# Router logits with 512 tokens moving, and attention rows from rounded halves, in the dense chunks of layer 0

### Which function is being tuned?

```python
# layer 0 attention (B=4, S=77 context rows)
agg = sum over the 13 chosen delays of softmax weight * v rolled by the delay
x = x + tanh(g_xattn[0]) * (agg @ Wo + bo)
# layer 0 feed-forward: E=8 experts, top 2, and a shared expert
h = layernorm(x)
logits = h @ router_weight.T                   # 8 columns, beside 2 of the shared gate
top_v, top_i = top_k(softmax(logits), 2)
shared = (silu(h @ shared_gate_w.T) * (h @ shared_up_w.T)) @ shared_down_w.T
out = experts(h) weighted by top_v / sum(top_v) + sigmoid(h @ shared_expert_gate_w.T) * shared
x = x + tanh(g_ffn[0]) * out
```

### What does the change do?

The logits of a chunk are made transposed (10 x 512): the router weights are stationary and 512 tokens move, six products instead of 24. ScalarE copies them to SBUF, and four transposes bring them back to token rows in bank 1. The attention matrix and vwo0 are split into rounded halves and multiplied as three products. shift_mt and its halves have one buffer each, so the load of chunk c+1 waits until the halves of chunk c exist. The buffers over, reach and reached now share lgT, and zero_row is dropped for zrow. vwo0 is split at the end of the first stage.

```diff
@@ first stage, end of ScalarE's and of VectorE's program
+                    act.wait_ge(vwo_out, B + 1)
+                    act.activation(vwo0_hi[:], vwo0[:], ACT.Copy).then_inc(v0_split, 1)
...
+                    dve.wait_ge(v0_split, 1)
+                    dve.tensor_tensor(vwo0_lo[:], vwo0[:], vwo0_hi[:].bitcast(F32), ALU.subtract)
@@ buffers
-            mt = sb("shift_mt", [S + 1, 2, CHUNK], at=two)
+            mt = sb("shift_mt", [S + 1, CHUNK], at=two)
+            mt_hi = sb("shift_hi", [S + 1, CHUNK], F32R, at=two)
+            mt_lo = sb("shift_lo", [S + 1, CHUNK], F32R, at=two)
+            lgT = sb("logitsT", [R0, CHUNK], at=two)
@@ sync engine
                     shifted(0)
-                    shifted(1)
...
                     for c in range(CHUNKS):
-                        if c + 2 < CHUNKS:
-                            sp.wait_ge(ap_mm, c + 1)
-                            shifted(c + 2)
+                        if c + 1 < CHUNKS:
+                            sp.wait_ge(mt_lo_ready, MLO + c + 1)
+                            shifted(c + 1)
                         clear(c)
@@ ScalarE
+                    def shifted_high(c):
+                        act.wait_ge(mt_in[c % 2], 16 * (c // 2) + 16)
+                        want(act, ap_mm, c)
+                        act.activation(mt_hi[:], mt[:], ACT.Copy).then_inc(mt_hi_ready, 1)
+
+                    def logits_out(c):
+                        act.wait_ge(lgT_mm, LTM + c + 1)
+                        act.activation(lgT[:], bank[0:R0, 0, :], ACT.Copy).then_inc(lgT_out, 1)
...
                             unit(c, 3)
+                        if n < CHUNKS:
+                            logits_out(n)
+                        if a < CHUNKS:
+                            shifted_high(a)
                         if n < CHUNKS:
                             tanh(n)
@@ VectorE
+                    def shifted_low(c):
+                        dve.wait_ge(mt_hi_ready, MHI + c + 1)
+                        dve.tensor_tensor(mt_lo[:], mt[:], mt_hi[:].bitcast(F32), ALU.subtract)\
+                           .then_inc(mt_lo_ready, 1)
...
                             product(c, 3)
+                        if a < CHUNKS:
+                            shifted_low(a)
                         if n < CHUNKS:
                             if n == 0:
-                                dve.wait_ge(consts0, CONST0 + 11)
+                                dve.wait_ge(consts0, CONST0 + 10)
                             route(n)
                             rank(n)
@@ TensorE
                     def attention(c):
-                        pe.wait_ge(mt_in[c % 2], 16 * (c // 2) + 16)
+                        pe.wait_ge(mt_lo_ready, MLO + c + 1)
+                        want(pe, lgT_out, LTO + c if c else 0)
...
-                            last = pe.matmul(bank[:, t // 2, (t % 2) * D:(t % 2 + 1) * D], mt[:, c % 2, t * P:(t + 1) * P],
-                                             vwo0[:, c // 2, :], start=True, stop=True)
+                            tok = slice(t * P, (t + 1) * P)
+                            last = product3(bank[:, t // 2, (t % 2) * D:(t % 2 + 1) * D], mt_hi[:, tok],
+                                            mt_lo[:, tok], vwo0_hi[:, c // 2, :],
+                                            vwo0_lo[:, c // 2, :], True, True)
...
                     def logits(c):
                         pe.wait_ge(ln_xT, 2 * (c + QB) + 2)
+                        for k in range(KD):
+                            last = product3(bank[0:R0, 0, :], wr_hi[:, k, :], wr_lo[:, k, :], x_hi[:, c % 2, k, :],
+                                            x_lo[:, c % 2, k, :], k == 0, k == KD - 1)
+                        last.then_inc(lgT_mm, 1)
+
+                    def logits_back(c):
+                        pe.wait_ge(lgT_out, LTO + c + 1)
                         for t in range(CT):
-                            for k in range(KD):
-                                tok = slice(t * P, (t + 1) * P)
-                                last = product3(bank[:, 0, t * R0:(t + 1) * R0], x_hi[:, c % 2, k, tok], x_lo[:, c % 2, k, tok],
-                                                wr_hi[:, k, :], wr_lo[:, k, :], k == 0, k == KD - 1)
+                            last = pe.transpose(bank[:, 1, P + t * R0:P + (t + 1) * R0], lgT[:, t * P:(t + 1) * P], ident[0:R0, 0:R0])
                         last.then_inc(lg_mm, 1)
...
                             down(c, 2)
                         if n < CHUNKS:
-                            ranks(n)
+                            logits_back(n)
                         if c >= 0:
                             down(c, 3)
+                        if n < CHUNKS:
+                            ranks(n)
                         if a < CHUNKS:
                             attention(a)
```

More of the change, by code:

```diff
@@ L121, in build @@
         wr0 = sb("wr0", [P, KD, R0], at=early)
-        vwo0 = sb("vwo0", [S + 1, B, D], at=early)
+        vwo0_lo = sb("vwo0_lo", [S + 1, B, D], F32R, at=early)
+        vwo0_hi = sb("vwo0_hi", [S + 1, B, D], F32R, at=early)
         bst = sb("bst", [P, 2, CT, 6], at=early)
@@ L210, in build @@
             bqk = sb("bqk", [S, B], at=one)
+            vwo0 = sb("vwo0", [S + 1, B, D], at=one)
             sT = sb("sT", [S, 2, CHUNK], at=one)
@@ L253, in build @@
             mask_in, mask_ready, mask_row, wq_ready = sem("mask_in"), sem("mask_ready"), sem("mask_row"), sem("wq_ready")
+            v0_split = sem("vwo0_split")
             d1 = sem("dve_steps_1")
@@ L649, in build @@
             cnt = sb("counts", [1, E0], at=two)
-            over = sb("over_threshold", [1, E0, T // (2 * P)], at=two)
+            over = lgT[0:1, BLOCKS * E0:BLOCKS * E0 + E0 * T // (2 * P)].rearrange("p (e j) -> p e j", e=E0)
             nblk = sb("expert_blocks", [1, E0], at=two)
@@ L653, in build @@
             frm = sb("blocks_before", [1, E0], at=two)
-            reach = sb("reached", [1, BLOCKS, E0], at=two)
-            reached = sb("reached_start", [1, BLOCKS, E0], at=two)
+            reach = lgT[0:1, 0:BLOCKS * E0].rearrange("p (i e) -> p i e", e=E0)
+            reached = reach
             owner = sb("owner", [1, BLOCKS], at=two)
@@ L664, in build @@
             clrtab = sb("clear_table", [1, E0], I32, at=two)
-            zero0 = sb("zero_row", [1, CHUNK], BF16, at=two)
             zrow = sb("zrow", [P, ROW], at=two)
@@ L682, in build @@
             d2 = sem("dve_steps_2")
+            mt_hi_ready, MHI = ex_ready, 1
+            mt_lo_ready, MLO = nm_ready, 1
+            lgT_mm, LTM = h_mm, 1
+            lgT_out, LTO = w_ready, 2
             moved = [sem(f"rows_moved{i}") for i in range(4)]
@@ L756, in shifted @@
                     def shifted(c):
-                        sp.dma_start(mt[0:S, c % 2, :], bass.AP(w_d.tensor, c // 2 * WROW + c % 2 * CHUNK,
+                        sp.dma_start(mt[0:S, :], bass.AP(w_d.tensor, c // 2 * WROW + c % 2 * CHUNK,
                                                                 [[1, S], [1, CHUNK]])).then_inc(mt_in[c % 2], 16)
@@ L825, in _ @@
                     pool.memset(onerow[:], 1.0).then_inc(onerow_ready, 1)
-                    pool.memset(zero0[:], 0.0).then_inc(consts0, 1)
                     pool.memset(allone0[:], 1.0).then_inc(consts0, 1)
@@ L858, in dispatch @@
                                 .then_inc(moved[c % 3], 16)
-                    pool.wait_ge(consts0, CONST0 + 11)
+                    pool.wait_ge(consts0, CONST0 + 10)
                     for c in range(-1, CHUNKS):
@@ L928, in store_part @@
                                 act.dma_start(dst, src).then_inc(part_out[q % 2], 16)
+                    def shifted_high(c):
[5 more added lines that the diff above has]
+                        act.activation(lgT[:], bank[0:R0, 0, :], ACT.Copy).then_inc(lgT_out, 1)
+                    act.wait_ge(mt_ones, 1)
+                    shifted_high(0)
                     for c in range(-1, CHUNKS):
-                        n = c + 1
+                        n, a = c + 1, c + 2
                         if c >= 0:
@@ L998, in _ @@
                     step = Chain(dve, d2, passed)
-                    dve.memset(mt[64:S + 1, :, :], 1.0).then_inc(mt_ones, 1)
+                    dve.memset(mt[64:S + 1, :], 1.0).then_inc(mt_ones, 1)
+                    def shifted_low(c):
+                        dve.wait_ge(mt_hi_ready, MHI + c + 1)
+                        dve.tensor_tensor(mt_lo[:], mt[:], mt_hi[:].bitcast(F32), ALU.subtract)\
+                           .then_inc(mt_lo_ready, 1)
                     def add_attention(c):
@@ L1034, in route @@
                         dve.wait_ge(lg_mm, c + 1)
-                        dve.tensor_copy(lg[:, par, :, :], bank[:, 0, 0:CT * R0].rearrange("p (t e) -> p t e", e=R0))\
+                        dve.tensor_copy(lg[:, par, :, :], bank[:, 1, P:P + CT * R0].rearrange("p (t e) -> p t e", e=R0))\
                            .then_inc(lg_out, 1)
@@ L1133, in block_table @@
```

(13 more changed lines are left out.)

### What did one profiled run look like?

The page is one execution under the profiler, slowest core; times in us unless marked ns, Lnnn a source line. Parts: engine busy times, 40 slices in busy tenths (PEclk is TensorE's granted clock), DMA queues, the critical chain, the costliest instruction groups (busy, mean ns, idle before and its releaser), DMA issues. The chain is left out here.

```text
span 1206.9 us, 19226 instructions
## 1 busy us (share of the span) xinstructions
PE 962.0 (80%) x5657; PEld 813.8 (67%) x5657; DVE 645.9 (54%) x2295; ACT 470.3 (39%) x1745; POOL 533.7 (44%) x588
## 2 busy tenths in 40 slices
PE   4779994799899993989927999999999995599800
PEld 3446842688778772988817888888888884587600
DVE  1520032566666651667626888888888874143310
ACT  1344132233222221656515657666566661222200
POOL 0210002145545543566633665455454444267781
PEclk9878695688888876999958999999999997799955
DMA  9354425167868678688568872341330300599867
GB/s 301 113 159 117 135 68 151 32 152 219 212 199 197 192 168 265 197 253 258 161 198 166 197 198 74 134 156 49 114 104 17 114 15 14 140 291 250 152 71 146
DMA packets 156663, 185.54 MB, mean 154 GB/s; under 512 B 15907, under 2 KB 136889, under 8 KB 156562
## 3 DMA queue, kind: packets, MB, share of 16 engines
q1 hardware_dynamic: 87186, 101.80, 29.7%
q0 software_dynamic: 30656, 46.46, 17.7%
q10 hardware_dynamic: 38720, 36.07, 9.8%
HBM read 96.19 MB, written 103.63 MB: 166 GB/s over the span
## 5 line engine op out<-in xcount | busy, mean ns | idle before, releaser
L1619 ACT ACTIVATE att<-bank,mx 128x77 f32<-128x77 f32 x512 | 159.6, 348 | 121.1 <-DVE mx L1683 121.1
L1582 POOL DMA_INDIRECT slots_d<-rows,place x128 | 128.1, 1000 | 77.9 <-DVE place L1771 47.1
L1619 ACT ACTIVATION_READ_ACCUMULATOR att<-bank,mx 128x1 f32 x512 | 118.0, 231 | 0.0
L881 POOL DMA_INDIRECT y_d<-rows,targets x78 | 81.7, 1047 | 63.7 <-DVE rows L1221 42.1
L1843 PE MATMUL bank<-vwo_hi,attT_hi 128*128 128x256 f32 x320 | 93.4, 292 | 0.0
L1844 PE MATMUL bank<-vwo_lo,attT_hi 128*128 128x256 f32 x320 | 90.5, 283 | 0.0
L1845 PE MATMUL bank<-vwo_hi,attT_lo 128*128 128x256 f32 x320 | 90.3, 282 | 0.0
L1698 DVE TENSOR_TENSOR attT_lo<-bank,attT_hi 128x512 fp32r<-128x512 f32 (+2 forms) x128 | 58.5, 479 | 49.4 <-ACT attT_hi L1609 35.6
L1843 PE MATMUL bank<-wqk_hi,xa_hi 128*128 128x462 f32 (+1 forms) x192 | 72.3, 377 | 7.5 <-DVE xa_lo L1688 5.3
L1243 PE MATMUL bank<-wd_hi,act_hi 128*128 128x256 f32 (+1 forms) x206 | 71.2, 345 | 2.4 <-POOL act_lo L849 2.3
L855 POOL DMA_INDIRECT slots_d<-rows,place x64 | 65.8, 1028 | 15.3 <-issue 15.1
(11 more groups left out here) (302 smaller groups left out, 2858.1 us busy)
## 6 DMA issues: line engine op xcount, KB each, us to landing
expert_gate_up<-in_wgu SPq DMA_DIRECT2D x40, 256.0 KB, 4.1
rows<-slots_d SPq DMA_DIRECT2D x39, 260.0 KB, 4.1
slots_d<-zrow SPq DMA_DIRECT2D x8, 1168.0 KB, 11.7
expert_rows<-slots_d SPq DMA_DIRECT2D x32, 292.0 KB, 3.9
x_res<-y_d POOLq DMA_DIRECT2D x14, 512.0 KB, 10.0
expert_down<-in_wd SPq DMA_DIRECT2D x40, 128.0 KB, 4.7
wqk_d<-wqk ACTq DMA_DIRECT2D x32, 154.0 KB, 3.1
vwo_d<-vwo ACTq DMA_DIRECT2D x16, 308.0 KB
```

The lines of the kernel that those rows point to most:

```text
L881: pool.indirect_dma_start(y0_d, bass.IndirectOffsetOnAxis(ap=tgt0[:, s % NY0, b:b + 1], axis=0), y_rows(s, b), None, bounds_check=T * K0 - ...
L1582: pool.indirect_dma_start(slots_d, bass.IndirectOffsetOnAxis(ap=place[:, 1 - par, k:k + 1], axis=0), rows[:, 1 - par, :], None, bounds_che ...
L1619: last = act.activation(att[:, par, h * S:(h + 1) * S], bank[:, a, i * S:(i + 1) * S], ACT.Exp, scale=-1.0, bias=mx[:, par, h:h + 1], accu ...
```

### How fast was the old version?

| | |
|---|---|
| median of 3 runs | 1206.55 us (1205.17 to 1206.79) |
| the profiled execution's own time | 1209.14 us |
| its span in the profile | 1206.9 us |
| TensorE matmul busy | 962.0 us (80%) |
| VectorE / ScalarE / GpSimd busy | 645.9 / 470.3 / 533.7 us |
| mean granted TensorE clock | 0.868 |

### What was expected?

TensorE was taken to bound the eight dense chunks. Five late turns lose 21 us, three others gain about 4, splitting vwo0 adds about 2: net about +19, so 1225 us, 8 in 10 between 1209 and 1236.

### Did it help?

New time over old: 1.0165, so slower.

| | us |
|---|---|
| kernel before, median of 10 runs | 1206.67 (1204.37 to 1213.58) |
| changed kernel, median of 10 runs | 1228.16 (1218.08 to 1237.57) |
| ratio after / before | 1.0165, 95% interval 1.0132 to 1.0197 |
| predicted | 1225, range 1209 to 1236 |

A forecast was written before the change was run, and what follows sets the result against it.

The forecast's parts named there:

- The main cause: Dense chunks: shift_mt's single buffer makes its load one turn later, both halves stand ahead of routing on VectorE; chance slower 0.83.
- The late turns: Five middle dense turns: loads late against routing, losing about 5, 6, 1.5, 3 and 5.5 us, sum 21.
- the half clock behind it: First late turn: TensorE idle 5 to 7 us and half clock after it, about 5 us lost in all.
- The landing: Load of shift_mt in the first late turn: 4 us behind a 512 KB load, landing at about 282.5.
- The turns with the load in time: The other three dense turns need no late load and gain about 4 us together.
- the 1 to 3 forecast for each turn: Each dense chunk: gain of 1 to 3 us from six wide logits products for 24 small ones, were that all.
- The start: Before the stage-one barrier: splitting vwo0 adds about 2 us; first chunk's splits add 1.3, given back by its faster attention.
- The attention products: Attention in dense chunks: twelve rounded products cost 1.4 to 2.6 us against 1.5 to 3.8, about even.
- a forecast of 19: Whole kernel: net loss of about 19 us, from late turns, turns in time and the vwo0 split.

### Why was the prediction right, and which of its terms were off?

**The main cause.** The change makes the load of the attention matrix (shift_mt) late, by leaving it one buffer, and puts the work that needs it, the two rounded halves, ahead of the routing in ScalarE's and VectorE's programs. Each waits there in order, so routing, ranks and the next attention rows wait for a load they do not all need. With that load issued two piece loads earlier, and nothing else altered, the kernel took 1203.3 us instead of 1228.2. With the load left late and the halves placed behind routing it took 1208.0. This was predicted, and both runs show it. The Trainium skill's page "PSUM — Partial Sum Buffer", section "Engine vs sequencer instructions", calls the ScalarE and VectorE queues strict FIFO; the trace of the changed kernel agrees: VectorE sat idle for 7.28 us up to 274.79, though TensorE's four transposes had brought the logits back by 270.3 (0.41 us from 269.87).

**The late turns.** The five middle turns, whose load would come late, were forecast to lose about 5, 6, 1.5, 3 and 5.5 us, 21 together. From the start of x_lo (the low half of the chunk's normalised rows, made just before the logits) to the addition of the attention rows they took 12.42, 12.41, 13.80, 14.03 and 12.40 us before, and 16.44, 17.20, 14.40, 16.92 and 16.56 after: losses of 4.0, 4.8, 0.6, 2.9 and 4.2, or 16.5. Which turns lose much and which little was right; four of the five were put too high, by 0.9 to 1.3 us each, and the fourth (3 for 2.9) was met. In the first of them attention was to start 3.1 us later and started 3.0 later (13.50 us after the start of x_lo against 10.49), so there the excess lies in what was added for the half clock behind it. The full turns, x_lo of chunk 2 to that of chunk 7, cost 17.7 (162.72 against 145.01).

**The landing.** The load of shift_mt was taken to need 4 us behind a 512 KB load. From its issue to ScalarE's first use of it the five late ones took 4.7, 3.1, 4.2, 5.2 and 3.1 us, 4.1 on average; only three of them stood right behind 512 KB (4.7, 4.2 and 5.2), the two of 3.1 behind pieces of 128 and 80 KB. The Trainium skill's page "DMA: Bandwidth & Descriptors", section "Queues, rings and completion order", says that descriptors are consumed in ring order on each DMA engine; the traces agree as far as they go, since the load took longer behind the larger pieces, and with no piece load ahead of it, at the start of stage two, 2.5 us in the kernel before and 3.3 in the changed one.

**The turns with the load in time.** They were to gain about 4 us together. From x_lo of chunk 0 to that of chunk 2 the changed kernel took 53.73 us against 59.83, and from x_lo to the routing of chunk 7 it took 4.70 against 6.33: 7.7 us, so this term was too small. The transposed logits alone, on the kernel before, took the time to 1193.6 us from 1207.1, by 13.4 us. Its profile shows 2.0 us a turn on average, in the middle of the 1 to 3 forecast for each turn.

**The start.** The split of vwo0 in front of the barrier was put at 2 us and stands at 190.81 to 193.12, 2.3. The first chunk's own splits were to be paid back by its faster attention; from the memset to its x_lo it took 18.33 us against 16.82, so 1.5 us were not.

**The attention products.** Twelve products of rounded halves instead of plain float32 ones were taken as about even, and apart from the splits of vwo0 and of the first chunk nothing was put down for them. With the load in time the whole change took 1203.3 us, 9.7 more than the transposed logits alone (1193.6). In the profiles 2.4 us of it lie before stage two, where vwo0 is split, and 6.8 between there and the routing of chunk 7 (219.3 against 212.5), so this term was too small. What makes up the 6.8 is not shown: 1.4 of it lie in the first chunk, and the granted clock behind the logits products fell to 0.72 in four of the seven turns after the first, instead of in one.

**What was missing.** The dense chunks of the profiled run lost 11.5 us, to which the 2.3 of the split come, and the stretch after them gave 2.0 back: 11.8 in all, against a forecast of 19. The median came out at +21.5 all the same. In the profiled run the difference lies in the expert blocks behind the dense chunks, which took 153.6 us instead of 141.9 although the change does not touch them; the prediction had no such term. So the total owes part of its closeness to luck: an overstated loss and a missing one. A second profile of the same kernel had the dense part at 241.9 (13.9 lost) and the expert blocks at 144.1, and was still 20.8 us slower than the kernel before beside it (one run each).

One reading of the profile was wrong too, though no term hangs on it: TensorE was put at 36.9 of 40 us busy from 280 to 320 us; it was busy for 38.6 there, and for 36.9 from 360 to 400.

**Still open.** How much of the median's 21.5 us belongs to the expert blocks, and what made the profiled executions only 15.7 us apart. The length of the expert blocks differed between two profiles of one kernel by 9.5 us, and only one profile of the kernel before is at hand.

### What carries over to other kernels?

When a buffer is made single to save space, find where its next load stands in the issuing queue, not only that the buffer is free: here it stood behind two loads that themselves wait for stores. Put work that needs a late transfer behind the urgent work of every in-order engine it runs on. Where a change has a gaining and a losing half, run each alone; here the gaining half was worth 13 us and was hidden by the other, which still cost about 10 us with its load in time.

### What did the runs show of the hardware beyond the forecast?

Two things. First, the granted clock around the logits. These are stretches of 12 us around one turn's logits, of the kernel before and of the one with the logits part alone (columns: TensorE, its weight loads, VectorE, ScalarE and GpSimd busy, granted clock, DMA share, GB/s):

```profile
275.00:287.00 12.00, 11.39 (x62) 10.75 (x63) 6.32 (x34) 0.84 (x2) 5.05 (x5) 0.72 0.94 265
```

```profile
268.00:280.00 12.00, 8.12 (x49) 6.47 (x50) 7.83 (x35) 2.22 (x5) 6.46 (x6) 1.00 0.96 295
```

Both turns begin with a wait of nearly 2 us for x_lo (1.94 and 1.80). Before, the clock fell from 2.4 to 1.2 GHz in the course of the 24 ten-column products (0.11 us apart up to 277.3, 0.21 us apart from there), and the down products behind them ran at the half clock; with the six 512-column products it stayed at 1.00 through these 12 us, though TensorE was busy for less of them. In the first 6 us from the first logits product the mean clock was 0.50 to 0.82 in all eight turns of the kernel before, and 1.00 in six of the eight with the logits part alone (0.71 and 0.72 in the others). So in such a turn part of the gain is the clock of the products behind the logits, not the logits alone. The wide products do not secure the clock: with the load issued earlier the same six products, after waits of 1.95 to 2.16 us for x_lo, saw it fall to 0.72 in four of the seven turns after the first, while in the changed kernel it stayed at 1.00 behind a wait of 2.04 us. What decides between the two is not shown.

Second, a stall in the expert blocks can cost more than itself. These are two neighbouring stretches of them in the changed kernel:

```profile
492.40:506.40 14.00, 9.97 (x82) 9.26 (x81) 8.19 (x20) 6.55 (x17) 8.70 (x8) 0.98 0.71 214
506.40:520.40 14.00, 13.69 (x92) 13.49 (x92) 8.19 (x20) 6.50 (x17) 4.86 (x5) 0.78 0.46 144
```

and the row of TensorE's timeline between them:

```profile
505.12 0.66 PE L1389 MATMUL bank<-ident,rows 128*128 128x128 f32 x4 [3.38 <-DMA rows<-slots_d]
```

After 3.38 us of waiting for rows the clock was down, and TensorE, busy for 13.69 of 14 us, got through 92 products. A stretch of the same length at full clock in the kernel before held 120:

```profile
500.50:514.50 14.00, 14.00 (x120) 13.71 (x119) 10.87 (x27) 9.13 (x22) 9.26 (x9) 1.00 0.74 215
```

That kernel's expert blocks stayed at 1.00 in every such stretch from 486.5 to 598.5. The changed kernel's fell below it in four of the eight from 492.4 to 604.4 (0.98, 0.78, 0.88, 0.88), its second profile in one (0.88) and the kernels of the experiments in one to four. That where the row loads meet the piece transfers decides this is argued from these rows, not shown.
